# Sixty-four experts with an inner width of 176: halves of 88 and 88 features in place of 128 and 48

### Which function is being tuned?

```python
xpad = jnp.concatenate([xf, jnp.zeros((1, D), xf.dtype)], axis=0)
xe = xpad[buf]                      # (64 experts, 128 rows, 256)
h = jax.nn.silu(jnp.einsum('ecd,eid->eci', xe, w1)) * jnp.einsum('ecd,eid->eci', xe, w3)   # (64, 128, 176)
ye = jnp.einsum('eci,edi->ecd', h, w2)                                                     # (64, 128, 256)
```

### What does the change do?

The 176 features are divided into two blocks of 88. The two blocks of a Silu then have the same partitions, and one instruction of ScalarE covers both (88 x 256), as does one product of VectorE. The second weights are loaded as rows 0 to 87 and 88 to 175. PSUM is laid out as before.

```diff
--- before.py
+++ after.py
@@ -1310,7 +1310,7 @@
 
     E, TOP, CAP = 64, 6, 128
     I = w2T.shape[1]
-    IB = I - P
+    IH = I // 2
     SI = s2T.shape[0]
     SC = (SI + P - 1) // P
     ROWS = E * CAP
@@ -1527,10 +1527,9 @@
 
         with Scope(nc, "exp") as s:
             NB = 4
-            wa, wb, wc = s.sb("wa", [P, NB, DC, 2 * I]), s.sb("wb", [P, NB, D]), s.sb("wc", [IB, NB, D])
+            wa, wb, wc = s.sb("wa", [P, NB, DC, 2 * I]), s.sb("wb", [IH, NB, D]), s.sb("wc", [IH, NB, D])
             xs, xT = s.sb("xs", [P, NB, D]), s.sb("xT", [P, 2, DC, CAP])
-            sa, sbb = s.sb("sa", [P, 2, CAP]), s.sb("sb", [IB, 2, CAP])
-            ha, hb = s.sb("ha", [P, 2, CAP]), s.sb("hb", [IB, 2, CAP])
+            sg, h = s.sb("sg", [IH, 2, 2 * CAP]), s.sb("h", [IH, 2, 2 * CAP])
             yo = s.sb("yo", [P, NB, D])
             pT, pH, pO = s.ps("pT", [P, 2, 512]), s.ps("pH", [P, 2, 512]), s.ps("pO", [P, 2, 512])
 
@@ -1549,8 +1548,8 @@
                         sp.dma_start(wa[:, u, :, :], w13T[e].rearrange("(c p) n -> p c n", p=P)).then_inc(wa_landed[u], 16)
 
                     def load_down(e, u):
-                        sp.dma_start(wb[:, u, :], w2T[e, 0:P, :]).then_inc(wb_landed[u], 16)
-                        sp.dma_start(wc[:, u, :], w2T[e, P:I, :]).then_inc(wb_landed[u], 16)
+                        sp.dma_start(wb[:, u, :], w2T[e, 0:IH, :]).then_inc(wb_landed[u], 16)
+                        sp.dma_start(wc[:, u, :], w2T[e, IH:I, :]).then_inc(wb_landed[u], 16)
 
                     def store(e, u):
                         sp.wait_ge(yo_ready, e + 3)
@@ -1592,10 +1591,10 @@
                         pe.wait_ge(wa_landed[u], i * 16 + 16)
                         pe.wait_ge(xT_ready, NB * i + u + 1)
                         for m in range(2):
-                            for j, w in ((0, P), (1, IB)):
+                            for j in range(2):
                                 for c in range(DC):
-                                    lo = m * I + j * P
-                                    last = pe.matmul(pH[0:w, a, (2 * m + j) * CAP:(2 * m + j + 1) * CAP], wa[:, u, c, lo:lo + w],
+                                    lo = m * I + j * IH
+                                    last = pe.matmul(pH[0:IH, a, (2 * m + j) * CAP:(2 * m + j + 1) * CAP], wa[:, u, c, lo:lo + IH],
                                                      xT[:, a, c, :], start=c == 0, stop=c == DC - 1)
                         last.then_inc(h_psum, 1)
 
@@ -1605,8 +1604,8 @@
                         pe.wait_ge(h_ready, NB * i + u + 1)
 
                         pe.wait_ge(yo_ready, NB * i + u + 1)
-                        pe.matmul(pO[:, a, 0:D], ha[:, a, :], wb[:, u, :], start=True, stop=False)
-                        pe.matmul(pO[:, a, 0:D], hb[:, a, :], wc[:, u, :], start=False, stop=True).then_inc(o_psum, 1)
+                        pe.matmul(pO[:, a, 0:D], h[:, a, 0:CAP], wb[:, u, :], start=True, stop=False)
+                        pe.matmul(pO[:, a, 0:D], h[:, a, CAP:2 * CAP], wc[:, u, :], start=False, stop=True).then_inc(o_psum, 1)
 
 
                     turn(0, 0)
@@ -1634,15 +1633,13 @@
                             act.wait_ge(xT_psum, e + 1)
                             nc.scalar.activation(xT[:, u, :, :], pT[:, u, 0:D].rearrange("p (c n) -> p c n", c=DC), ACT.Copy).then_inc(xT_ready, 1)
                             act.wait_ge(h_psum, e + 1)
-                            nc.scalar.activation(sa[:, u, :], pH[:, u, 0:CAP], ACT.Silu)
-                            nc.scalar.activation(sbb[:, u, :], pH[0:IB, u, CAP:2 * CAP], ACT.Silu).then_inc(silu_ready, 1)
+                            nc.scalar.activation(sg[:, u, :], pH[0:IH, u, 0:2 * CAP], ACT.Silu).then_inc(silu_ready, 1)
 
                 @block.vector
                 def _(dve):
                     def product(e, u):
                         dve.wait_ge(silu_ready, e + 1)
-                        nc.vector.tensor_tensor(ha[:, u, :], sa[:, u, :], pH[:, u, 2 * CAP:3 * CAP], ALU.mult)
-                        nc.vector.tensor_tensor(hb[:, u, :], sbb[:, u, :], pH[0:IB, u, 3 * CAP:4 * CAP], ALU.mult).then_inc(h_ready, 1)
+                        nc.vector.tensor_tensor(h[:, u, :], sg[:, u, :], pH[0:IH, u, 2 * CAP:4 * CAP], ALU.mult).then_inc(h_ready, 1)
 
                     def evacuate(i, u, first=False):
                         dve.wait_ge(o_psum, NB * i + u + 1)
```

### What does the profiler show before the change?

One profiled execution on the slowest core, in us unless ns is written; L12 is line 12 of the kernel. 1 busy time (PEld: TensorE's weight loads), 2 busy tenths in 40 slices (PEclk: granted clock), 3 DMA queues, 4 the chain that ended last, 5 costly groups with the idle time before them and its releaser, 6 DMA issues. The chain is left out here.

```text
span 4858.1 us, 78399 instructions
## 1 busy us (share of the span) xinstructions
PE 4129.3 (85%) x26940; PEld 2897.8 (60%) x26947; DVE 3018.5 (62%) x5531; ACT 2574.7 (53%) x4806; POOL 1205.1 (25%) x769
## 2 busy tenths in 40 slices
PE   7638999999956794046999999999999999999799
PEld 4434555555524563013677777777777777788644
DVE  4347777777745223487666666666666666666575
ACT  4416777777742110023666666666666666666300
POOL 0045655565505103303221111112111111100000
PEclk9858999999988897557999999999999999999899
DMA  0000000000021474400000000000000000000000
GB/s 23 22 7 8 8 9 9 9 9 9 2 94 78 151 209 135 138 0 27 1 1 15 1 15 1 1 15 1 15 1 15 1 1 15 1 1 1 8 0 17
DMA packets 92757, 130.20 MB, mean 27 GB/s; under 512 B 15640, under 2 KB 81472, under 8 KB 91072
## 3 DMA queue, kind: packets, MB, share of 16 engines
q1 hardware_dynamic: 83200, 100.49, 6.6%
q0 software_dynamic: 9216, 25.18, 1.5%
HBM read 92.60 MB, written 33.03 MB: 26 GB/s over the span
## 5 line engine op out<-in xcount | busy, mean ns | idle before, releaser
L2429 PE MATMUL xb_pS<-xb_qe,xb_eT 128*128 128x256 f32 x3328 | 846.8, 384 | 35.4 <-ACT xb_qe L2269 22.4
L2506 PEld LDWEIGHTS xb_pV<-xb_eK,xb_sc 128*128 128x128 f32 x6656 | 777.5, 192 | 54.8 <-issue 43.5
L2506 PE MATMUL xb_pV<-xb_eK,xb_sc 128*128 128x129 f32 x6656 | 778.9, 275 | 4.0 <-ACT xb_sc L2348 4.0
L2290 ACT ACTIVATE xb_sc<-xb_pS,xb_rk 128x256 f32<-128x256 f32 x1536 | 637.4, 471 | 210.9 <-PE xb_pS L2429 189.8
L2429 PEld LDWEIGHTS xb_pS<-xb_qe,xb_eT 128*128 128x128 f32 x3328 | 590.3, 192 | 152.7 <-issue 56.0
L2236 DVE TENSOR_TENSOR xb_sc<-xb_sc,xb_pM 128x1664 f32<-128x1664 f32 x256 | 471.6, 1884 | 105.8 <-PE xb_pM L2527 104.3
L1065 ACT ACTIVATE xa_probs<-xa_pS 128x512 f32<-128x512 f32 x832 | 453.5, 598 | 72.6 <-PE xa_pS L1196 54.4
L2413 PE MATMUL xb_pS<-xbw_wk,xb_eT 128*128 128x512 f32 x832 | 419.2, 595 | 5.2 <-ACT xb_sq L2275 5.2
L2348 ACT ACTIVATE xb_sc<-xb_sc 128x1664 f32<-128x1664 f32 x256 | 407.7, 1592 | 29.9 <-DVE xb_sc L2236 29.9
L2161 DVE TENSOR_REDUCE xb_kss<-xb_sq 128x4 f32<-128x512 f32 x416 | 283.7, 684 | 213.2 <-ACT xb_sq L2275 203.3
L877 DVE TENSOR_REDUCE xa_mpart<-xa_pA 128x1 f32<-128x1024 f32 x256 | 313.1, 1223 | 113.9 <-PE xa_pA L1169 111.6
(11 more groups left out here) (465 smaller groups left out, 6563.8 us busy)
## 6 DMA issues: line engine op xcount, KB each, us to landing
exp_wa<-in_moe_w13T SPq DMA_DIRECT2D x64, 352.0 KB, 3.3
expert_in<-route_zeros SPq DMA_DIRECT2D x4, 2048.0 KB, 14.5
exp_xs<-expert_in SPq DMA_DIRECT2D x64, 128.0 KB, 2.2
exp_wb<-in_moe_w2T SPq DMA_DIRECT2D x64, 128.0 KB, 2.2
expert_out<-exp_yo SPq DMA_DIRECT2D x64, 128.0 KB, 2.0
xb_eT<-in_ctxT SPq DMA_DIRECT2D x8, 800.5 KB, 4.4
xa_eT<-in_ctxT SPq DMA_DIRECT2D x8, 792.5 KB, 4.0
xb_eK<-in_ctx_rows SPq DMA_DIRECT2D x8, 768.0 KB
```

The costliest lines, as they stand in the source:

```text
L2290: ins = nc.scalar.activation(dst, src, ACT.Copy, scale=r)
L2429: last = pe.matmul(pS[:, at_, (kt % 2) * S:(kt % 2) * S + S], eT[:, epar, kt * P:kt * P + P], qe[:, par, :], start=True, stop=True)
L2506: last = pe.matmul(pV[:, t, 0:HD + 1], sc[:, sp_, kt, t * P:(t + 1) * P], eK[:, par, kt, 0:HD + 1], start=kt == 0, stop=kt == KT - 1)
```

### How fast was the old version?

| what | value |
|---|---|
| time, median of 3 runs | 4863.09 us (4858.76 to 4864.49) |
| time of the profiled execution | 4859.82 us |
| its span | 4858.1 us |
| TensorE matmuls busy | 4129.3 us (85%) |
| TensorE weight loads busy | 2897.8 us (60%) |
| VectorE busy | 3018.5 us (62%) |
| ScalarE busy | 2574.7 us (53%) |
| first and last start of an instruction on the hidden features in PSUM | 1629.8 and 1878.1 us |

### Did it help?

The kernel now needs 1.2% less time.

| what | before | after |
|---|---|---|
| time, median | 4863.57 us (4858.76 to 4864.49) | 4802.27 us (4800.27 to 4809.67) |
| ratio, 95% interval | | 0.988 (0.9867 to 0.9892) |
| span of the profiled execution | 4858.1 us | 4807.9 us |
| TensorE matmuls busy | 4129.3 us | 4074.9 us |

The kernel is 61 us (1.2%) faster. The profiled execution of the new kernel is the slowest of its four. Its stage of the experts starts 4.0 us later than before (first hidden matmul at 1634.0 for 1630.0 us) and is 57.3 us shorter (to 1823.8, for 1877.1); what follows is 3.1 us longer. So the gain lies in the stage: 4.0 - 57.3 + 3.1 gives the 50.2 us between the spans.

What follows compares the result with a forecast made beforehand. The prediction took TensorE to bound the stage of the experts. Its terms, 0 over the 64 experts and about 0.1 us once behind the last, summed to 0 us within the spread: 4862.5 us, between 4854 and 4871 us.

Steps and rivals of the forecast that it cites:

- Step 1: Stage of the experts: TensorE sets the pace, busy all 60 us from 1700 at clock 1.00; VectorE 14.41 us, ScalarE 11.18.
- Step 2: Matmuls of an expert: equally many, same sum of loaded columns, so 16 hidden records again take 2.39 us; change 0.
- Step 3: Behind the hidden products: merged Silu and product save perhaps 0.1 us, showing only once, behind the last expert; 64 experts give 0.
- Step 4: Second weights' loads: 88 and 88 rows carry the same bytes, about three turns early; DMA share 0.72 bears some unevenness; 0 us.
- The rival named as strongest: Hidden matmuls: loads of 88 columns don't hide, 0.16 us each for 0.149; 11 us slower, 4874 us; chance of slower 0.07.

### Why was the prediction wrong?

It forecast no change, 4862.5 us; the kernel took 4802.27 us for 4863.57 us, 61 us less.

**The cause.** TensorE paused each time that the piece of its array in use changed between small (64 or fewer columns or rows) and large (72 or more): between 128 and 48 columns in the hidden products and on the way to the projection down, and between 128 and 48 rows in the projection and on the way to the next transpose. With 128 and 48 there were six such changes for an expert. At each, the next matmul record (a float32 matmul leaves two, as does its weight load) started 202 to 205 ns after the last one, where 109 to 112 ns are the rule (307 to 309 for 215 behind the wider products), with the load of the new weights starting only together with it, not under the running matmul, and the second start came late too. Together that is 1.00 us for an expert. Halves of 88 have no such change, and an expert that waits for nothing takes 2.833 us in place of 3.847 us, which would be 65 us over 64 experts. Four runs of variants of the kernel before show it, one suspect at a time:

- the same instructions ordered so that the columns change twice less for an expert: 4841.18 us, 22 us less;
- the 48 rows of the second projection padded to 128 with zeros, so that the rows never change: 4838.53 us, 25 us less;
- halves of 112 and 64: 4866.63 us, nothing gained (ratio 1.0004, 0.9995 to 1.0014);
- halves of 104 and 72, with two functions and two products: 4802.66 us, all of the gain.

**Step 1, TensorE sets the pace: right, but read wrongly.** It was busy for 60 of 60 us before, at a granted clock of 1.00 (2.4 GHz). Busy there held pauses: in the same 60 us the new kernel started 441 matmul records for 344. The record of a matmul lasts 275 ns and the next starts after 109 ns, so a pause of 100 ns leaves no gap in the row.

**Step 2, the price of the matmuls: the step that failed.** The prediction took the mean of 2.39 us over the 16 records of the hidden products of an expert, 149 ns, as the price of one, and argued that it goes by the sum of the columns loaded, which is the same for 128 and 48 as for 88 and 88. The size of a load was right (158 ns measured, 157 estimated), and so was that their sum stays. But loads inside a run of one shape are hidden: records of 128, 88 and 48 columns start every 111 to 112, 109 and 109 ns. What made 149 ns of it was three changes among the sixteen records and the entries behind them. In the new kernel the sixteen took 1.91 us, where the same 2.39 us were expected. The other half of the pauses lay where the prediction put nothing: the entry into the projection down, the change inside it and the one to the next transpose cost 194 + 199 + 143 ns = 0.54 us per expert. The trace of the kernel before held the hint: idle time of the weight loads of 0.18 us before the second eight loads of an expert and of 0.33 us at each change of rows, put down to "issue", and 14.3 us in all ahead of the loads of 48 columns. The prediction said nothing of it; the matmuls beside it show no gap.

The Trainium skill, TensorEngine Tiling (Array Packing), section Tiling Modes (Key Properties), says that "Changing tiling mode (not just tile) drains the TensorE", and lists modes of 128, 64 and 32 rows or columns. The trace agrees with its effect, 205 ns for 109 at the change, and the runs with 64 as a boundary: 64 beside 112 paused, 72 beside 104 did not. That a piece of 64 or fewer runs in another mode, and that it is the array that empties, no trace here shows.

**Step 3, functions and products off the path: right.** ScalarE took 379 ns for one function where two took 277 and 257 ns, VectorE 418 ns for 286 and 273 ns. The variant with 104 and 72, which keeps them apart, took 4802.66 us, as the new kernel's 4802.27 us; so merging them is worth nothing that shows.

**Step 4, the loads of 88 rows bring no harm: right for them, with something new beside them.** Nothing waited for the weights. But experts that follow each other faster raised the busy share of the DMA engines from 0.72 to 0.89, and the input rows, issued 3.8 us ahead of their transpose in the median (5.8 us before, both from the records), landed after 3.5 us in place of 2.2, and up to 5.4 us. TensorE waited for them in nearly half of the experts: 2.976 us in the mean, 2.833 us without. That is 9 us of the 65 us not collected in this execution, the longest of four; in the variant with halves of 104 and 72 and the same bytes it was 2.906 us for 2.837 us, or 4 us over the 64 experts. With 160 of the 784 KB per expert left out, an expert took 2.834 us in the trace and the waits all but went; the timed runs, 4798.95 us, were too close to 4802 us to confirm the size.

**The rival named as strongest** (a bend in the price over the widths, worth 11 us either way) rested on the same step: it asked how the price depends on each width, and not on the one before it. The chance of 0.85 for no change leaned on it as well.

### What carries over to other kernels?

Divide an uneven dimension so that all parts are above 64, in rows and in columns of the loaded weights (104 and 72 or 88 and 88 for 176, not 128 and 48), and where that can't be had, group matmuls of one shape or pad the small one: here each change cost 0.13 to 0.20 us. No width between 64 and 72, and no change between two small widths, was run. A TensorE that is busy 100% need not be at its peak: look at start to start of its records, and at "issue" idle of its weight loads. When the busiest engine becomes quicker, here 2.83 us for an expert in place of 3.85, the issues in its step come closer to their use and the landings later: the input rows went from 5.8 us ahead of their use and 2.2 us to land to 3.8 and 3.5 us.

### What did the runs show of the hardware?

- A float32 weight load took 122, 138, 143, 158, 170, 179 and 191 ns for 48, 64, 72, 88, 104, 112 and 128 columns, and in the projection down 184 ns for 48 rows and 188 to 190 ns for 128. Between matmuls of one class (all 64 or fewer, or all 72 or more) nearly none of it showed, as matmul records with 128 columns streamed started every 109 ns, and every 111 to 112 ns with loads of 128 columns. The Trainium skill, TensorE: Matmul & The Clock Gate, section Step-by-step: what each phase is for, says that the load's time goes by the number of columns, not of rows; the trace agrees for these loads. Those of the transposes, also 128 columns, took 140 ns, for a reason that no run shows.
- A change between 64 or fewer and 72 or more, in rows or in columns, cost 91 to 96 ns at the change and 38 to 105 ns behind it. In the hidden products the part behind it grew with the columns of the load that came late: 38, 51, 91 and 104 ns for 48, 64, 112 and 128 columns. Changes from 88 to 128, 72 to 104 and 128 to 104 cost nothing at the change (109 ns) and 5 ns or less behind it.
- 80 rows of zeros in a contraction cost nothing (0.59 us for a pair over 128 rows), and saved 344 ns per expert by keeping all pieces at 128 rows.
